# A two-chain GRU on one core: the order of VectorE's operations, with each chain's new h issued behind the other chain's reset product

**Profiler page.** The page is one execution under the profiler, slowest core; times in us unless marked ns, Lnnn a source line. Parts: engine busy times, 40 slices in busy tenths (PEclk is TensorE's granted clock), DMA queues, the critical chain, the costliest instruction groups (busy, mean ns, idle before and its releaser), DMA issues.

```text
span 1076.1 us, 16280 instructions
## 1 busy us (share of the span) xinstructions
PE 984.9 (92%) x5185; PEld 759.6 (71%) x5185; DVE 846.5 (79%) x2074; ACT 569.5 (53%) x1288; POOL 777.7 (72%) x820
## 2 busy tenths in 40 slices
PE   6999999999999999999999999999999999999996
PEld 4556887777777777777777777777777777777774
DVE  3344778888888888888888888888888888888887
ACT  3334555555555555555555555555555555555554
POOL 5575777777777777777777777777777777777760
PEclk9999999999999999999999999999999999999999
DMA  9997555555555555555555555555555555555550
GB/s 357 402 368 259 160 158 158 158 158 159 156 159 156 159 157 159 156 158 156 159 156 158 156 159 157 158 157 158 157 158 157 157 158 157 159 156 159 156 154 9
DMA packets 59697, 185.75 MB, mean 173 GB/s; under 512 B 14830, under 2 KB 16408, under 8 KB 59672
## 3 DMA queue, kind: packets, MB, share of 16 engines
q0 software_dynamic: 49920, 152.09, 49.2%
q1 hardware_dynamic: 8356, 32.47, 7.6%
q10 hardware_dynamic: 1396, 0.91, 0.3%
HBM read 159.35 MB, written 26.07 MB: 172 GB/s over the span
## 4 chain that ended last, share of the span: by engine, by line
DVE 50%; ACT 19%; issue 16%; PE 11%; DMA 2%; DVEq 1%; SPq 0%; ACTq 0%
ACT cand L491 18%; DVE rh L550 17%; DVE bank L559 16%; DVE pre L553 15%; PE bank L318 5%; DVE h L562 2%; DMA rows<-turned 1%; PE bank L393 1%; PE bank L358 1%; PE bank L387 1%; PE bank L359 1%; PE bank L363 1%; PE bank L389 1%; DVEq L558 1%; PE bank L323 1%
## 5 line engine op out<-in xcount | busy, mean ns | idle before, releaser
L302 POOL DMA_INDIRECT arena<-table,row_table x760 | 718.5, 945 | 238.3 <-issue 222.7
L491 ACT ACTIVATE cand<-pre,bi 128x256 f32<-128x256 f32 x400 | 203.3, 508 | 369.5 <-DVE pre L553 369.5
L387 PE MATMUL bank<-h,U_sb 128*128 128x256 f32 x800 | 277.4, 428 | 68.2 <-DVE h L562 68.2
L559 DVE SCALAR_TENSOR_TENSOR bank<-bank,cand 128x256 f32<-128x256 f32 x400 | 173.2, 433 | 122.5 <-ACT cand L491 120.8
L393 PE MATMUL bank<-h,U_sb 128*128 128x256 f32 x800 | 240.3, 382 | 0.0
L389 PE MATMUL bank<-h,U_sb 128*128 128x256 f32 x800 | 237.9, 379 | 0.0
L387 PEld LDWEIGHTS bank<-h,U_sb 128*128 128x128 f32 x800 | 119.1, 188 | 158.3 <-DVE h L562 158.3
L375 PE MATMUL bank<-ident,arena 128*128 128x128 f32 x1520 | 228.0, 273 | 0.0
L375 PEld LDWEIGHTS bank<-ident,arena 128*128 128x128 f32 x1520 | 189.7, 140 | 38.2
L489 ACT ACTIVATE bank<-bank,b_gates 128x256 f32<-128x256 f32 x400 | 179.0, 448 | 62.4 <-PE bank L393 19.2
L550 DVE SCALAR_TENSOR_TENSOR rh<-bank,br,r 128x256 f32<-128x256 f32 x400 | 191.5, 479 | 11.1 <-ACT r L487 8.7
(11 more groups left out here) (57 smaller groups left out, 229.7 us busy)
## 6 DMA issues: line engine op xcount, KB each, us to landing
table<-proj SPq DMA_DIRECT2D x24, 768.0 KB, 5.2
arena<-table,row_table POOLq DMA_INDIRECT x760, 3.0
arena<-in_L_rec_emb SPq DMA_DIRECT2D x12, 512.0 KB, 10.5
rows<-turned SPq DMA_DIRECT2D x12, 512.0 KB, 10.6
raw<-rows,row_table POOLq DMA_INDIRECT x40, 4.7
seq<-in_r_item_seq ACTq DMA_DIRECT2D x1, 400.0 KB, 10.6
table<-proj SPq DMA_DIRECT2D x2, 192.0 KB
out_probs<-probs SPq DMA_DIRECT2D x1, 200.0 KB, 2.9
```

The lines of the kernel that those rows point to most:

```text
L302: pool.indirect_dma_start(ring_rows(s, k), None, table, bass.IndirectOffsetOnAxis(row_table[:, t, k:k + 1], 0)).then_inc(s_slot[s][k], 16)
L387: pe.matmul(reset_sum[c], U_sb[:, D:2 * D], h[c][:, :], start=False, stop=True, skip_group_check=True).then_inc(s_reset[c], 1)
L491: act.activation(cand[c][:, :], pre[c][:, :], ACT.Tanh, bias=bi[:, 2:3]).then_inc(s_tanh[c], 1)
L559: dve.scalar_tensor_tensor(out=update_sum[c], in0=update_sum[c], scalar=1.0, in1=cand[c][:, :], op0=ALU.subtract, op1=ALU.mult).then_inc(s ...
```

**Timings so far.**

| what | value |
|---|---|
| time, median of 3 runs | 1079.12 us |
| the profiled execution | 1077.92 us, span 1076.1 us |
| TensorE (PE) busy | 984.9 us, 92% |
| VectorE (DVE) busy | 846.5 us, 79% |
| ScalarE (ACT) busy | 569.5 us, 53% |
| GpSimd (POOL) busy | 777.7 us, 72% |
| chain that ended last | DVE 50%, ACT 19%, issue 16%, PE 11% |
| gathers of line 302, issue to landing, median | 3.0 us |
| granted TensorE clock, mean | 0.994 |

**Reference program.**

```python
def step(h, inp):
    x_t, m_t = inp
    mx = x_t @ W + b_i
    mh = h @ U + b_r
    z = jax.nn.sigmoid(mx[:, :D] + mh[:, :D])
    r = jax.nn.sigmoid(mx[:, D:2 * D] + mh[:, D:2 * D])
    hh = jnp.tanh(mx[:, 2 * D:] + r * mh[:, 2 * D:])
    h_new = z * h + (1.0 - z) * hh
    h = jnp.where(m_t[:, None], h_new, h)
    return (h, None)
h_last, _ = jax.lax.scan(step, h0, (xs, ms))
logits = h_last @ Wout + bout
return jax.nn.softmax(logits, axis=-1)
```

**Change tried.** VectorE's five operations are split into three functions, and the new h of a chain is issued behind rh of the other chain: the order over one step becomes rh0, h1 (of the step before), pre0, zh0, zc0, rh1, h0, pre1, zh1, zc1. Before it was rh0, pre0, zh0, zc0, h0, rh1, pre1, zh1, zc1, h1. The operations and their waits are the same. The last h of chain 1 is issued behind the loop. No other engine's program is changed.

```diff
--- before.py
+++ after.py
@@ -542,24 +542,37 @@
             dve.wait_ge(s_params, 16 * 5)
             dve.tensor_tensor(b_gates[:, :], bi[:, 0:2], br[:, 0:2], ALU.add).then_inc(s_bias, 1)
 
+            def reset_h(t, c):
+
+                dve.wait_ge(s_cand[c], t + 1)
+                dve.wait_ge(s_r[c], t + 1)
+                dve.scalar_tensor_tensor(out=rh[c][:, :], in0=cand_h[c], scalar=br[:, 2:3], in1=r[c][:, :],
+                                         op0=ALU.add, op1=ALU.mult).then_inc(s_rh[c], 1)
+
+            def new_h(t, c):
+                dve.wait_ge(s_zc[c], t + 1)
+                dve.tensor_tensor(h[c][:, :], zh[c][:, :], update_sum[c], ALU.subtract).then_inc(s_h[c], 1)
+
+            def rest(t, c):
+                dve.wait_ge(s_rh[c], t + 1)
+                dve.tensor_tensor(pre[c][:, :], rh[c][:, :], cand_x[c], ALU.add).then_inc(s_pre[c], 1)
+                dve.wait_ge(s_z[c], t + 1)
+                dve.tensor_tensor(zh[c][:, :], update_sum[c], h[c][:, :], ALU.mult).then_inc(s_zh[c], 1)
+
+                dve.wait_ge(s_zh[c], t + 1)
+                dve.wait_ge(s_tanh[c], t + 1)
+                dve.scalar_tensor_tensor(out=update_sum[c], in0=update_sum[c], scalar=1.0, in1=cand[c][:, :],
+                                         op0=ALU.subtract, op1=ALU.mult).then_inc(s_zc[c], 1)
+
             def one_step(t):
-                for c in BOTH:
-
-                    dve.wait_ge(s_cand[c], t + 1)
-                    dve.wait_ge(s_r[c], t + 1)
-                    dve.scalar_tensor_tensor(out=rh[c][:, :], in0=cand_h[c], scalar=br[:, 2:3], in1=r[c][:, :],
-                                             op0=ALU.add, op1=ALU.mult).then_inc(s_rh[c], 1)
-                    dve.wait_ge(s_rh[c], t + 1)
-                    dve.tensor_tensor(pre[c][:, :], rh[c][:, :], cand_x[c], ALU.add).then_inc(s_pre[c], 1)
-                    dve.wait_ge(s_z[c], t + 1)
-                    dve.tensor_tensor(zh[c][:, :], update_sum[c], h[c][:, :], ALU.mult).then_inc(s_zh[c], 1)
-
-                    dve.wait_ge(s_zh[c], t + 1)
-                    dve.wait_ge(s_tanh[c], t + 1)
-                    dve.scalar_tensor_tensor(out=update_sum[c], in0=update_sum[c], scalar=1.0, in1=cand[c][:, :],
-                                             op0=ALU.subtract, op1=ALU.mult).then_inc(s_zc[c], 1)
-                    dve.wait_ge(s_zc[c], t + 1)
-                    dve.tensor_tensor(h[c][:, :], zh[c][:, :], update_sum[c], ALU.subtract).then_inc(s_h[c], 1)
+
+                reset_h(t, 0)
+                if not isinstance(t, int) or t > 0:
+                    new_h(t - 1, 1)
+                rest(t, 0)
+                reset_h(t, 1)
+                new_h(t, 0)
+                rest(t, 1)
 
             for t in range(RAW):
                 one_step(t)
@@ -569,6 +582,7 @@
                     one_step(RAW + turn * RING + s)
 
             over_table_steps(dve, one_turn)
+            new_h(STEPS - 1, 1)
 
             dve.wait_ge(s_logit_ps, 1)
             dve.tensor_tensor(logits[:, :, :],
```

**Estimate beforehand.** The prediction took GpSimd's gathers to bound the kernel once the ring's lead is used up: last landing 1048.5 us, plus 4.1 and 7.9 us, gives a span of about 1060.5 us against 1076.1. It forecast 1063.5 us, range 1059 to 1068 us.

**Effect.** The kernel now needs 1.3% less time.

The kernel after takes 1063.53 us (median of 4 runs, 1063.21 to 1069.15), against 1078.26 us before in the same series (4 runs, 1077.1 to 1080.52). By the medians 14.7 us are gained, 1.4%; the ratio estimated from the single runs is 0.9874 with a 95% interval of 0.9845 to 0.9903, so 1.3%, and either way the kernel is faster. The profiled execution is the slowest of those after, 1069.15 us with a span of 1067.3 us; the other three have spans of 1061.4 to 1062.0 us. Two more runs of the kernel after, not in this median, took 1063.83 and 1066.45 us (spans of 1062.0 and 1064.6 us).

The account below looks back on a forecast made before the run.

Parts of the forecast that it names:

- VectorE's loop falls to about 2.17 us: VectorE in the table steps: rh to rh falls from 2.40 to about 2.17 us as h's wait for zc leaves the loop.
- The 0.35 us from zc to the other chain's rh: VectorE in the table steps: the other chain's rh follows zc after about 0.35 instead of 0.81 us.
- the 0.74 from rh to pre: VectorE in the table steps: with h between them, rh and pre start about 0.74 instead of 0.52 us apart.
- its loop adds up to the same pace: TensorE's loop from h to the same chain's next h: about 4.33 us for two half steps, VectorE's pace.
- The feared slower outcome: h waits behind a late rh and reaches TensorE later: 0.2 us more in 400 half steps, about 1159 us; chance slower 0.03.
- 400 x 0.23 = 90 us: Gain from the faster recurrence loop alone, 0.23 us in each of 400 half steps; most expected to be lost to GpSimd.
- the 20 raw half steps: Raw steps: bound by TensorE, with slack for h there, so the ring should fill and first come free as before.
- The gathers stay at 1.25 us and take nearly all of it back: GpSimd's gathers stay at 1.25 us each, 2.50 us a half step; the faster recurrence eats some 16 us of lead, then waits.
- the same margin of 1.5 us: The ring's first reuse after the raw steps: a slot comes free as before, with a margin of 1.5 us.
- From the last landing 4.1 us to the last h, 7.9 us from there, so a span of 1060.5 us: Kernel's end: last gather lands at about 1048.5 us, 4.1 us to h's end, unchanged 7.9 us after; span about 1060.5 us.
- the forecast of 1063.5 us: Whole kernel's predicted time: 1063.5 us, range 1059 to 1068 us; chances 0.94 faster, 0.03 the same, 0.03 slower.

**Why the prediction was right.**

The main cause. VectorE's new order makes a table half step 2.18 us long instead of 2.39 (380 of them, 80 us), but GpSimd can issue the two gathers of a half step only every 2.50 us. The kernel lives on the lead of the 12-slot ring until about 520 us and is bound by the gathers from then on. Of the 80 us it keeps 14.7, about the lead that the old kernel had left over at its end (some 16 us from the last gather's landing to the transposes that use it). The number that shows it: with one gather a half step instead of two the new order takes 998.6 us and the old order 1079.0 us.

1. *VectorE's loop falls to about 2.17 us because h no longer waits for its own zc inside it.* Right: rh follows rh after 2.18 us at 300 us in the trace after. The 0.35 us from zc to the other chain's rh measured 0.39, the 0.74 from rh to pre 0.73.

2. *TensorE gets h later, but its loop adds up to the same pace.* Right, and nearly a tie. At 300 us the round is: rh of one chain at 300.62 us, h of the other at 301.02, its reset matmul at 301.48, its r at 302.22 and its rh at 302.80, which is 2.18 us for a half step and 4.36 for two, where 4.33 was predicted. In it rh starts 0.10 us after the end of r (302.70), the same distance as zc after the end of the candidate that releases it (302.31 and 302.41). So these rows suggest that r, and no longer VectorE's own order, lets rh start, and that this is the 0.39 instead of 0.35 us; no run isolates it. Between 160 and 490 us the weight loads of the reset matmul (line 387) still wait 0.21 us for h in each half step (31.3 us in 151), before 0.42 (57.9 in 138), and TensorE is busy for 299.0 of the 300 us from 200 to 500 us. The feared slower outcome, an h held up behind a late rh, exists for longer times in the stage bound by gathers (waits of rh for r: 73.3 us over the run, before 8.7). There it costs next to nothing: of the 35.5 us that the weight loads of line 387 wait for h in the whole run, only 4.2 lie outside the stretch from 160 to 490 us.

3. *The gain without the gathers would be 400 x 0.23 = 90 us.* Too large (and the product is 92). Measured on the two orders with halved gathers it is 80.4 us, which is 380 x 0.21. The term took in the 20 raw half steps, which the prediction itself called bound by TensorE; in the trace after rh comes every 2.98 us there (120.47, 123.45), as before (120.37, 123.35). And it counted 0.23 us where the trace gives 2.40 - 2.18 = 0.22. The end did not depend on this term.

4. *The gathers stay at 1.25 us and take nearly all of it back.* Right: 1.252 us in the trace after. The ring was also reused for the first time without a wait for its slot, as predicted: the slot came free at 158.35 us and its gather started at 159.85, the same margin of 1.5 us. Delaying all ring gathers by eight others (10 us) made the new kernel 9.5 us longer and left the old one at 1078.2 us, so the gathers set the end after the change and did not before. The Trainium skill (Perfetto Trace Analysis, "What 'DMA-bound' means") counts a kernel as bound by DMA too when the issuing engine's sequencer is solid with DMA slices, and takes such a stretch for descriptor generation and not for the movement of data. The trace agrees as far as it goes: 0.95 us of issue and 0.30 us to the next one, over and over, at a DMA share of only 0.55. The same page ("Identifying the Most-Contended Engine") goes by occupancy for VectorE and GpSimd, calls the engine with the highest the most contended, and does not use the busy share of matmuls for TensorE. Here the measurement differs: over the run GpSimd is busy for 73% and VectorE for 75%, and from 600 to 1000 us, where every half step waits for a gather, for 302.6 and 304.9 of 400 us. Issuing without a break, GpSimd shows only 76%.

5. *From the last landing 4.1 us to the last h, 7.9 us from there, so a span of 1060.5 us.* Close for the unprofiled runs (spans of 1061.4 to 1062.0), less so for the profiled one, whose trace shows why: its gathers began 2.9 us later (99.7 instead of 96.8 us), they took 1.9 us more in sum, and from the last landing at about 1053.3 us to the end of h there were 6.3 instead of 4.1 us. The last is because one gather landed 4.5 us after its issue instead of 3.0, six gathers before the last, so that the recurrence arrived behind its schedule and no longer waited for the last gather. Together: 1060.5 + 4.8 + 2.2 - 0.2 (7.7 us instead of 7.9 behind h) = 1067.3 us. How the tail of the unprofiled runs is made up no trace shows. The late start goes with TensorE's granted clock in the projection, between 40 and 60 us: in the traces where it was 1.00 there the first gather of projected rows starts at 96.7 to 97.3 us, where it was 0.91 at 98.3 and 98.6, and in this one, with 0.83, at 99.7. That the forecast of 1063.5 us meets the median of 1063.53 to the decimal is luck: the sum gives a span of 1060.5 us and so, with the 1.8 us by which the time exceeds the span, 1062.3 us; the other 1.2 us have no term.

A further check of the same reading: with h of chain 0 left in its old place and only that of chain 1 moved, the recurrence runs at 2.27 us a half step while the ring has a lead, and the kernel takes 1062.2 us, the same as with both moved within the intervals.

**What to carry to other kernels.**

Before a loop is made faster, compare the rate of each engine that feeds it through a buffer with the loop's pace, not with its own waits: a producer that never holds anyone up can be slower than its consumer and live on a lead. The lead left at the end (here the last gather's landing against the last use, about 16 us) is then about all that a faster loop can give, however much the operations save; here half of the edit was enough to reach it. To see what is behind such a limit, lighten the producer under both the old and the new order.

**What was not expected of the hardware.**

One late gather had a second cost. TensorE waited 1.99 us for it, and then its granted clock fell: by windows of TensorE in the kernel after (length, busy time and count of PE, granted clock, DMA share, GB/s)

```profile
1040.00:1045.00 5.00, 4.48 (x26) 1.00 0.55 161
1045.00:1047.00 2.00, 0.41 (x3) 1.00 0.54 151
1047.00:1051.00 4.00, 3.61 (x12) 0.59 0.60 161
1051.00:1055.00 4.00, 4.00 (x24) 0.98 0.26 82
```

that is near the lower level, 1.2 of 2.4 GHz, for about 4 us. The timeline has the reset matmuls of that stretch at 1.02 us, and a half step later at 0.60 us:

```profile
1047.39 0.44 PE L375 MATMUL bank<-ident,arena 128*128 128x128 f32 x2 [1.99 <-DMA arena<-table,row_table]
1047.67 1.02 PE L387 MATMUL bank<-h,U_sb 128*128 128x256 f32 x2
...
1051.30 0.60 PE L387 MATMUL bank<-h,U_sb 128*128 128x256 f32 x2
```

Not every wait does this. Of the waits of TensorE's matmuls for a gather between 500 and 1040 us all but one last 0.17 to 0.53 us, and the granted clock is 1.00 there. The one exception is nearly as long as the wait above, and its clock stayed at 1.00 as well in the 4 us behind it:

```profile
1022.33 0.44 PE L375 MATMUL bank<-ident,arena 128*128 128x128 f32 x2 [1.77 <-DMA arena<-table,row_table]
```

The other traces of the new order are alike: after waits of 2.50 us (one chain moved) and 2.27 us (eight more gathers) the granted clock fell to 0.50 and 0.53 in a window of 2 us, after one of 1.72 us (eight more gathers) it stayed at 1.00. What decides between them no run was made to show.

The late gather is the same one, sixth before the last, in these three traces: it is issued at 1042.81 us with the last at 1050.34, at 1039.50 with 1047.0 (one chain moved), and at 1048.03 with 1055.5 (eight more gathers). The DMA view shows what it coincides with. While it is under way, between 1044 and 1045 us of the kernel after, a load of instructions runs through the same DMA engines:

```profile
q8 instruction: 1, 0.02, 8.1%
```

The earlier long wait has the same company: the gather issued at 1017.8 us lands after 4.5 us, with such a load between 1019 and 1020 us. In the kernel before, a load of this queue between 1028 and 1030 us goes with a gather that lands after 4.4 us, and the ring's lead hides it. Between 200 us and the last gather no trace of these three kernels (before, after, one chain moved) has a gather over 3.3 us in a stretch of 10 us without such a load. That the load delays the gather is the likely reading; no run was made to test it.
